# Writing the head and the tail of a state-space and expert layer out on their own

### What does this kernel compute?

```python
# B, L, HID = 4, 512, 512; H, P, N, G, K = 128, 64, 128, 8, 4; E, K2, R = 8, 2, 16
def attn(x):
    proj = x @ in_proj_w.T                       # gate | x, B, C | dt
    xBC = silu(conv1d_causal(xBC, conv_w) + conv_b)
    dt = clip(softplus(dt + dt_bias), 0, None); A = -exp(A_log)
    cum = cumsum(dt * A)                         # within a chunk
    scores = (C @ B.T) * exp(cum_i - cum_j, lower triangle) * dt
    y = scores @ hs + (C * exp(cum)) @ carried_state + D * hs
    g = y * silu(gate)
    g = g * rsqrt(mean(g * g, per group) + 1e-5) * norm_w
    return g @ out_w.T
def ffn(x):
    weights, selected = top_k(x @ gate_w.T, 2); weights = softmax(weights)
    return x @ base_w.T + base_b + 2.0 * lora(x, lora_A, lora_B, weights, selected)
x = x + layernorm(attn(layernorm(x)))
x = x + layernorm(ffn(layernorm(x)))
```

### What was edited?

The slots ahead of pair 0 and behind the last pair go; each engine's head and tail are written as a sequence of their own. In the head, tile statistics wait for the input's load alone, and the parameters have semaphores of their own. The four turned tiles take banks pO0 to pO3, and dt's products take pW and pY; two of the turned copies lie in S. B and C of the first group and x of pair 0 are projected before the sums of the decay, x of pair 0 in pO1; gate 0, x 1, gate 1 and x 2 are projected before the first product within a pair. In every row the softplus lives in the four tiles of the row's accumulator, has ten VectorE operations where it had twelve, with one addition moved to GpSimd; VectorE's copy of a turned tile goes to ScalarE in row 0. In the tail, the last two pairs' state products precede the output product of the pair before, the last sum of squares precedes the last output product, which signals each bank by itself, and the last row's base products are split from the low-rank part and go to banks pO0 to pO3. GpSimd's last additions to the sum of squares and the last tile's final addition go to VectorE. The last row's inputs are loaded seven slots earlier.

```diff
+        ring, latest = [pA[0], pA[1]], []
+
+        def add_item(key, bank=None):
+
+            if bank is None:
+                bank = ring[0]
+                ring.reverse()
+            n = len(item_at)
+            item_at[key] = n
+            bank_of[n] = bank
+            behind[n] = next((m for m, other in reversed(latest) if other is bank), None)
+            latest.append((n, bank))
+            if key[0] in ("x", "b", "c"):
+                conv_at[key] = len(conv_at)
+            if key[0] in ("x", "b", "c", "g"):
+                w_at[key] = len(w_at)
+
+
+        for key, bank in (
+                (("pt", 0), pO[0]), (("pt", 1), pO[1]), (("pd", 0), pW), (("pt", 2), pO[2]), (("pd", 1), pY),
+                (("pt", 3), pO[3]), (("pd", 2), pW), (("pd", 3), pY), (("b", 0), None), (("c", 0), None),
+                (("x", 0), pO[1]), (("pc", 0), pY), (("pr", 0), pO[0]), (("pq", 0), pW), (("g", 0), pO[2]),
+                (("x", 1), pO[3]), (("g", 1), None)):
+            add_item(key, bank)
...
+        for step, t in (("ft", 0), ("fr", 0), ("ft", 1), ("fr", 1), ("ft", 2), ("fr", 2), ("fl", 0), ("ff", 0),
+                        ("ft", 3), ("fr", 3), ("fl", 1), ("ff", 1), ("fl", 2), ("ff", 2), ("fl", 3), ("ff", 3)):
+            add_item((step, LAST + t), {"fr": (pW, pY)[t % 2], "ff": pO[t]}.get(step))
...
+        def soft_tiles(b):
+
+            return (x_tile(CH * b + t) for t in range(CH))
+
+        def i_xnT(n):
+
+            if n in (2, 3):
+                return S[:, 1, n - 2, :, :]
+            return xnT[:, n % 2, :, :]
 
...
-                sp.dma_start(wdt[:, :, :], a["wdt"]).then_inc(par_in, 16)
-                sp.dma_start(bias_b[:, :], a["dt_bias"].partition_broadcast(P)).then_inc(par_in, 16)
-                sp.dma_start(a_b[:, :], a["a_log"].partition_broadcast(P)).then_inc(par_in, 16)
+                sp.dma_start(wdt[:, :, :], a["wdt"]).then_inc(wdt_in, 16)
+                sp.dma_start(bias_b[:, :], a["dt_bias"].partition_broadcast(P)).then_inc(bias_in, 16)
+                sp.dma_start(a_b[:, :], a["a_log"].partition_broadcast(P)).then_inc(a_in, 16)
+                load_raw(0)
+                load_raw(1)
                 sp.dma_start(par[:, :, :], a["params"]).then_inc(par_in, 16)
-                for n in range(NRAW):
+                for n in range(2, NRAW):
                     load_raw(n)
                 sp.dma_start(base_b[:, :], a["base_b"].partition_broadcast(P)).then_inc(ffn_in, 16)
+                for n in FIRST[0:3]:
+                    store_wc(n)
+                store_cum(0)
+                store_ec(0)
+                load_cum(0)
+                load_ec(0)
+                load_cum(1)
+                load_cum(2)
+                for n in FIRST[3:]:
+                    store_wc(n)
+                for n in range(NRAW, len(raw_at)):
+                    if raw_slot[n] < 0:
+                        load_raw(n)
+                for n in brought[-2]:
+                    store_wc(n)
...
                 def output(q):
                     u, p = divmod(q, XC)
+                    if q == 0:
+                        pe.wait_ge(dl_ok, 1)
+                        pe.wait_ge(gated, 1)
+                        pe.wait_ge(conved, conv_at["x", 1] + 1)
...
+                        if q == NPAIR - 1:
+                            mm.then_inc(o_last, 1)
+                    if q < NPAIR - 1:
+                        mm.then_inc(o_mm, 1)
 
...
                     pe.wait_ge(low_ok, n + 1)
                     bank_free(m)
-                    pe.transpose(pA[m % 2][0:ER, 0:P], rout[:, n % CH, E:NR], ident[:, :]).then_inc(item, 1)
-
-                def expert(n):
+                    pe.transpose(bank_of[m][0:ER, 0:P], rout[:, n % CH, E:NR], ident[:, :]).then_inc(item, 1)
+
+                def expert_base(n):
+                    m = item_at["ff", n]
+                    pe.wait_ge(f_xT, n + 1)
+                    if n >= LAST:
+                        pe.wait_ge(acc_ok, CH * UNITS - TILES + n + 1)
+                    bank_free(m)
+                    for k in range(KT):
+                        pe.matmul(bank_of[m][:, :], f_xnT(n)[:, k, :], base[:, k, :], start=(k == 0), stop=False)
+
+                def expert_low(n):
                     m = item_at["ff", n]
                     pe.wait_ge(lowT_ok, n + 1)
-                    bank_free(m)
-                    for k in range(KT):
-                        pe.matmul(pA[m % 2][:, :], f_xnT(n)[:, k, :], base[:, k, :], start=(k == 0), stop=False)
-                    pe.matmul(pA[m % 2][:, :], lowT[:, n % 2, :], lb[:, :], start=False, stop=True).then_inc(item, 1)
+                    pe.matmul(bank_of[m][:, :], lowT[:, n % 2, :], lb[:, :], start=False, stop=True).then_inc(item, 1)
 
                 pe.wait_ge(consts, 5)
-                pe.wait_ge(par_in, 64)
+                turn_x(0)
+                turn_x(1)
+                pe.wait_ge(wdt_in, 16)
+                dt_product(0)
+                turn_x(2)
+                dt_product(1)
+                turn_x(3)
+                dt_product(2)
+                dt_product(3)
+                project("b", 0)
+                project("c", 0)
+                project("x", 0)
+                sum_decay("pc", 0)
+                sum_decay("pr", 0)
+                turn_cum(0)
+                project("g", 0)
+                project("x", 1)
+                pe.wait_ge(neg_ok, 1)
+                score(0)
+                project("g", 1)
+                pe.wait_ge(cumT_ok, 1)
+                turn(0)
+                turn_b(0)
+                project("x", 2)
+                carry(0)
...
+                    if k >= NPAIR - 2 and is_pair(k):
+                        across(k)
+                    if k == NPAIR:
+                        sum_squares(u - 1)
                     if is_pair(k - 1):
                         output(k - 1)
-                    if is_pair(k):
+                    if k < NPAIR - 2:
                         across(k)
-                    if 0 < k <= NPAIR and p == 0:
+                    if 0 < k < NPAIR and p == 0:
                         sum_squares(u - 1)
                     if is_pair(k + 2):
                         project("g", k + 2)
                     if is_pair(k + 1):
                         carry(k + 1)
-                    if p == SCORE and u + 1 < UNITS and k >= -3:
+                    if p == SCORE and u + 1 < UNITS:
                         score(u + 1)
-                    if p == SCORE + 1 and u + 1 < UNITS and k >= -2:
+                    if p == SCORE + 1 and u + 1 < UNITS:
                         turn_b(u + 1)
+                turn_f(LAST)
+                pe.wait_ge(ss_ok, UNITS)
+                pe.wait_ge(yi_ok, NPAIR)
+                route(LAST)
+                turn_f(LAST + 1)
+                pe.wait_ge(y_ok, NPAIR)
+                route(LAST + 1)
+                expert_base(LAST)
+                turn_f(LAST + 2)
+                route(LAST + 2)
+                turn_low(LAST)
+                expert_low(LAST)
+                turn_f(LAST + 3)
+                route(LAST + 3)
+                expert_base(LAST + 1)
+                turn_low(LAST + 1)
+                expert_low(LAST + 1)
+                expert_base(LAST + 2)
+                turn_low(LAST + 2)
+                expert_low(LAST + 2)
+                expert_base(LAST + 3)
+                turn_low(LAST + 3)
+                expert_low(LAST + 3)
...
+                copy_x(0)
+                copy_x(1)
+                hi_x(0)
+                copy_x(2)
+                hi_x(1)
+                copy_x(3)
+                hi_x(2)
+                hi_x(3)
+                hi_c(FIRST[0])
+                act.wait_ge(a_in, 16)
                 act.activation(a_b[:, :], a_b[:, :], ACT.Exp).then_inc(a_exp, 1)
+                exp_soft(0)
+                hi_c(FIRST[1])
+                hi_c(FIRST[2])
+                ln_soft(0)
+                act.wait_ge(par_in, 16)
+                first_tap("b", 0)
+                hi_c(FIRST[3])
+                first_tap("c", 0)
+                hi_c(FIRST[4])
+                exp_dl(0)
+                exp_ec(0)
+                hi_c(FIRST[5])
+                silu("b", 0)
+                first_tap("x", 0)
+                for n in brought[-2]:
+                    hi_c(n)
+                silu("c", 0)
+                first_tap("x", 1)
+                silu("x", 0)
+                silu_gate(0)
+                silu("x", 1)
+                copy_bt(0)
+                decay_lag(0)
+                decay(0)
+                decay_lag(1)
+                decay(1)
+                hi_o(0)
+                for n in brought[-1]:
+                    hi_c(n)
...
+                    if u == UNITS - 1:
+                        dve.wait_ge(o_last, c + 1)
+                    else:
+                        dve.wait_ge(o_mm, XC * (u + 1))
...
+                def copy_x(n):
```

(115 more changed lines are left out.)

269 lines of the change are left out of this document (148 added, 121 removed).

### Where does the old version spend its time?

How to read it: one execution, slowest core, us unless ns; L and a number is a source line. 1 busy time by engine, 2 the same in 40 slices (tenths; PEclk the granted TensorE clock), 3 DMA queues, 4 the chain that set the end, 5 groups by cost and what they waited for, 6 DMA issues and landing times. The chain is left out here.

```text
span 3441.4 us, 58494 instructions
## 1 busy us (share of the span) xinstructions
PE 3300.6 (96%) x19408; PEld 2696.3 (78%) x19408; DVE 2416.5 (70%) x4143; ACT 2616.7 (76%) x5071; POOL 1822.2 (53%) x1612
## 2 busy tenths in 40 slices
PE   5999999989999999999999999999999999999995
PEld 3787888877887787887888777887888878788883
DVE  4677677777677776767667777668667777666664
ACT  3999988879877777777877776777777777777781
POOL 1677777767555444544444444545444544444443
PEclk8999999999999999999999999999999999999997
DMA  3777777767655555555665555565556555565651
GB/s 148 261 270 265 244 262 260 266 228 256 239 196 183 181 193 202 188 192 177 202 203 199 180 189 184 203 205 190 188 192 203 188 189 184 178 199 197 200 175 36
DMA packets 240168, 696.33 MB, mean 202 GB/s; under 512 B 29952, under 2 KB 67072, under 8 KB 239744
## 3 DMA queue, kind: packets, MB, share of 16 engines
q1 hardware_dynamic: 239872, 692.60, 59.2%
HBM read 577.13 MB, written 115.34 MB: 201 GB/s over the span
## 5 line engine op out<-in xcount | busy, mean ns | idle before, releaser
L539 PE MATMUL pA<-xT,Wc 128*128 128x512 f32 x6912 | 1742.0, 401 | 14.3 <-DVE conv L951 10.2
L539 PEld LDWEIGHTS pA<-xT,Wc 128*128 128x128 f32 x6912 | 1262.1, 189 | 268.7 <-issue 13.0
L605 PE MATMUL pO<-Wo,gT 128*128 128x512 f32 x3072 | 784.8, 404 | 12.8 <-issue 12.5
L951 DVE SCALAR_TENSOR_TENSOR conv<-pA,par,conv 128x511 f32<-128x511 f32 (+2 forms) x960 | 716.2, 746 | 59.8 <-ACT conv L754 37.0
L605 PEld LDWEIGHTS pO<-Wo,gT 128*128 128x128 f32 x3072 | 571.5, 191 | 144.6 <-issue 24.7
L1295 POOL TENSOR_TENSOR y<-y,yi 128x384 f32<-128x384 f32 x256 | 266.8, 1042 | 716.2 <-DVE yi L1017 716.1
L795 ACT ACTIVATE S<-S,tok 128x128 f32<-128x128 f32 x2048 | 627.8, 389 | 8.3
L1280 POOL TENSOR_TENSOR xw<-xdt,tok 128x384 f32<-128x384 f32 x256 | 215.5, 842 | 523.1 <-DVE xdt L999 523.1
L986 DVE TENSOR_TENSOR S<-S,Gm 128x1024 f32<-128x1024 f32 x256 | 473.1, 1848 | 0.0
L779 ACT ACTIVATE sgate<-pA 128x512 f32<-128x512 f32 x256 | 151.5, 592 | 416.8 <-POOL y L1300 409.5
L1304 POOL TENSOR_TENSOR gT<-y,gT 128x512 fp32r<-128x512 f32 x256 | 382.6, 1495 | 107.6 <-ACT gT L834 100.9
(11 more groups left out here) (141 smaller groups left out, 3446.1 us busy)
## 6 DMA issues: line engine op xcount, KB each, us to landing
Wc<-scratch_wc SPq DMA_DIRECT2D x432, 512.0 KB, 5.8
S<-scratch_cum SPq DMA_DIRECT2D x256, 512.0 KB, 4.3
Wo<-scratch_wo SPq DMA_DIRECT2D x192, 512.0 KB, 4.1
scratch_wc<-Wc SPq DMA_DIRECT2D x144, 512.0 KB, 6.3
EC<-scratch_ec SPq DMA_DIRECT2D x512, 96.0 KB, 2.9
scratch_wo<-Wo SPq DMA_DIRECT2D x64, 512.0 KB, 4.5
raw<-in_wc SPq DMA_DIRECT2D x73, 256.0 KB, 3.7
base<-in_wc SPq DMA_DIRECT2D x71, 256.0 KB, 3.8
```

What stands on the lines that cost most here:

```text
L539: mm = pe.matmul(pA[n % 2][:, :], Wc[:, w % NW, wl, k, :], xT[:, (u // GROUPS) % 2, xl, k, :], start=(m == 0), stop=(m == 3 * KT - 1))
L605: mm = pe.matmul(pO[c][:, :], gT[:, gl, c * P:(c + 1) * P], Wo[:, q % NO, wl, :], start=(p == 0 and m == 0), stop=(p == XC - 1 and m == 2))
L951: ins = dve.scalar_tensor_tensor(out=conv[:, t % 2, s:], in0=pA[n % 2][:, 0:SEQ - s], scalar=tap_of(kind, q, TAPS - 1 - s), in1=conv[:, t ...
```

### How fast was the old version?

| what | value |
|---|---|
| time, median of 3 runs | 3434.5 us |
| time of the profiled execution | 3443.3 us |
| its span | 3441.4 us |
| TensorE busy with matmuls | 3300.6 us (96%) |
| ScalarE busy | 2616.7 us (76%) |
| VectorE busy | 2416.5 us (70%) |
| GpSimd busy | 1822.2 us (53%) |
| TensorE busy in the first and last of 40 slices | 5 tenths each, 9 in all others |
| TensorE clock granted in those slices | 0.8 and 0.7, 0.9 or more in all others |

### Faster or slower?

Change in run time: -0.91%.

The changed kernel takes 3402.3 us, the median of four runs (3397.8 to 3404.0), against 3435.0 us for the kernel before in four runs beside them (3425.8 to 3435.6). The ratio is 0.9909, with a 95% interval of 0.9889 to 0.9929. The profiled execution took 3400.9 us, its span is 3398.8 us. Before's median in the later sets was 3438 to 3439 us.

A forecast was written before the change was run, and what follows sets the result against it. The prediction took TensorE to bound the kernel between its ends, with gains where TensorE waits in head and tail: 3434.5 - 29 - 16 = 3389.5, rounded to 3389 us, range 3375 to 3402 us.

The forecast's parts named there:

- Head, 29 us predicted: From the start through the first product within a pair: TensorE's waits shrink, a net gain of 29 us.
- The early start: In the head, statistics start on the input alone, not on the parameters too: about 5 us.
- The filling of TensorE's wait for the softplus: In the head, products of B, C and the first pair fill most of TensorE's 15.2 us wait.
- The first product within a pair, put near 58 us: In the head, this product was to begin near 58 us instead of 87.75, one more projection already behind it.
- ScalarE's queue is what remains: In the head, ScalarE's taps, SiLUs and decays remain in front of the first product within a pair; no separate size.
- Body, "almost as they were", 0 us: Between the ends, the pairs' slots stay almost as they were for TensorE; no gain or loss in the sum.
- Tail, first half, 8 us predicted: Last state product and sum of squares go ahead of output products, so the accumulation begins some 8 us earlier.
- Tail, second half, the experts' overlap in banks of their own, 8 us predicted: At the end, the last row's four tiles' experts overlap in separate banks: 8 us more.
- The slower rival, 0.22 us lost in every slot: In the body, ScalarE's backlog or GpSimd's added step costs 56 us over 256 slots, giving 3446 us; chance of slower 0.02.

### Why the prediction missed

The kernel became 33 us faster (36 in later sets of runs), and the main cause is the head: VectorE's skip step (D times x) of pair 12 begins at 204.3 us instead of 238.2, 33.9 us earlier, and with the new head alone the kernel took 3411.5 us against 3438. The prediction had 45 us (3435 to 3389, range 3375 to 3402), and the measured 3402.3 lies just above its range. Two steps of it failed: the 8 us for the overlap of the last row's experts, read from idle time that stands ahead of them, of which the runs show 0.6; and the body put at nothing, in which one addition moved to GpSimd cost 11 to 15 us. That the total came so near is in part luck: the head gave 5 us more than its term, and hides half of the 9.5 us that the tail, 6.5 us by the traces, gave less than its 16.

**Head, 29 us predicted: right in its cause, too small in size.** The head was 34 us shorter up to pair 12. The early start, put at 5 us, was worth 8: with the wait for all parameters put back the kernel took 3410.8 us. The filling of TensorE's wait for the softplus was worth 5 to 7: with the three projections moved behind it, TensorE waited 13.2 us again and the kernel took 3407.6. The largest part, argued from the traces and not shown by a run, is that the softplus no longer stands behind VectorE's convolutions of B and C: its first step moved from 44.17 to 15.54 us. Some 7 us come without the new order: with the old head and the new tail the first projections took 3.0 us each instead of 4.2 to 5.5, and the shorter softplus 10.7 instead of 12.1. The first product within a pair, put near 58 us, came at 50.4. That ScalarE's queue is what remains fits the runs: from 50 to 60 us ScalarE is busy 9.89 us of 10, and unread products that raised TensorE's clock there from 0.51 to 0.95 gained 1 us at most.

**Body, "almost as they were", 0 us: kept as a net, failed underneath.** Between the skips of pairs 12 and 252 the mean of the traces went from 3098.2 to 3099.8 us. That is two things that cancel. In rows 1 to 3 the softplus's addition that moved to GpSimd stands in that queue behind a pair's sum, gate and sum of squares. VectorE waits 5.1 us for it in each of the three rows; TensorE waits 7.0, 3.7 and 3.7 us for a state behind that, and then runs a projection in 4.6 to 4.9 us that takes 3.0 ahead of the wait, at a clock of 0.59 in row 2. With the addition back on VectorE and nothing else changed the kernel took 3391.1 us, inside the range; with it ahead of the pair's sum on GpSimd, 3387.4. So one placement cost 11 to 15 us, three to four times the 3.9 us that its three executions last. Against it stands a gain that the prediction hadn't either: with the addition on VectorE the body took 3092.3 us, 5.9 less than before. Which part of the change gives that wasn't split; the softplus's fewer steps are one candidate. The prediction named GpSimd's added step only as a rival spread over 256 slots; it acts in three, and was left out of the sum.

**Tail, first half, 8 us predicted: right, behind the new head.** The last state products and the sum of squares go ahead of output products, and the accumulation begins 49.4 us after the skip of pair 252 before, 41.4 after. With the old tail under the new head the kernel took 9.0 us more than with both new.

**Tail, second half, the experts' overlap in banks of their own, 8 us predicted: the term that was mis-sized most.** With the experts in the old order and the two old banks the kernel took 3403.0 us, 0.6 more. The 9.30 busy us of 20 that the term went by are those of 3380 to 3400 us, where no base product ran. They ran from 3412 us on, and from 3410 to 3430 TensorE was busy 17.7 us of 20 before the change already, with three waits of 0.77 us for a bank's reader. So there was little for banks of their own to fill. What can still be had there is clock: in the changed kernel it was 0.50 from 3357 to 3367 us; the first base product took 5.44 us, the three others 3.60 each, one after another, when the clock was back at 1.00. Twelve unread products, three ahead of the last sum of squares and nine ahead of the experts, held the clock at 1.00 and took the kernel to 3396.1 us, 6.3 us less. The prediction had seen the low clock and named it as what remains, and put its 8 us on overlap.

With the addition back on VectorE the total came out near the prediction for partly wrong reasons: by the skip steps of that kernel's trace the head gave 34 us, the body 6 and the end 8.5, where 29, 0 and 16 were put.

The slower rival, 0.22 us lost in every slot, didn't come true: the body as a whole grew by 1.6 us, not 56.

**Open.** The new tail with the old head took 3437.2 us, no less than before, though in its traces the head was 7 us and the end 8 us shorter; its body was up to 8 us longer, and the three traced executions were faster than the median. Why the tail pays only behind the new head wasn't found. Of the 34 us of the head, some 20 aren't split by a run that changes one thing. The traced executions of before were long ones (3438.0 to 3443.3 us), so head, body and end add up to 39 us where the medians differ by 33 to 36.

### What carries over to other kernels?

A step that is moved to an idle engine is priced by its place in that engine's queue and by who waits for it, not by its duration: here the softplus's addition on GpSimd, 1.29 us, three times, cost 11 to 15 us until it was put ahead of the work that waits for the pair's input. Before counting on overlap in a tail, see that TensorE's idle time stands where the work to be overlapped runs, and look at the granted clock there; twelve products that nobody reads gave 6 us, new banks and a new order of the experts 0.6. Where another engine is full, as ScalarE was in the head, the same trick gave 1 us at most.

### What did the runs show of the hardware?

VectorE's multiply of two 128x512 tiles takes 0.69 us in row 0 of the changed kernel, where GpSimd is idle, and 1.75 us in the softplus of rows 1 to 3, where a step of GpSimd on such tiles began 0.08 us before it and ended 1.2 us after its start. The line's group, minimum, median and longest in ns, shows one short and three long, and the timeline has GpSimd's step beside the second of the long ones:

```profile
L1275 DVE TENSOR_TENSOR acc<-acc x4: 692/1751/1754, 26.5 to 2368.6; 128x512 f32<-128x512 f32 x4
```

```profile
1536.20 1.28 POOL L1553 TENSOR_TENSOR gT<-y,gT 128x512 fp32r<-128x512 f32 x1
```

Who begins first matters here. With the addition earlier on GpSimd the same multiply began 0.23 us ahead of GpSimd's sum and took 0.68 us in all three rows; the sum took 1.33 us, where it took 1.02 in the changed kernel, and VectorE's next steps were the long ones.

The Trainium skill, "GPSIMD Engine Reference", section "4.1 Engine selection", puts elementwise additions on VectorE and calls GpSimd about twice as slow for two inputs. The trace agrees: 1.29 us for the softplus's addition on GpSimd, and 0.68 us for the same addition when it was put back on VectorE.

A low clock of TensorE cost very different amounts in two places of the same kernel: raising it from 0.50 to 1.00 at the end gave 6.3 us, raising it from 0.51 to 0.95 in the head 1 us at most.
